# First expert weights, slot table and gathers moved into the attention's block

### What is the reference?

```python
x = x + attention(conditioner(x))                 # x: 32 blocks x 128 tokens x 512
h = adapter_layernorm(x, language)                # cond2
xf = h.reshape(4096, 512)
scores = softmax(xf @ router_w)                   # 8 experts
expert_weights, top_experts = top_k(scores, 2)
for k in range(2):                                # first and second choice
    # up to 512 tokens for each expert, in the order of the tokens
    xe = xf[tok_idx]                              # gather
    ye = gelu(xe @ w1[e]) @ w2[e]                 # 512 -> 2048 -> 512
    out += scatter(ye) * expert_weights[:, k]
x = x + out + bias
```

### What does the change do?

Tiles of the expert phase (both weights, their stage and sums, the gathered rows, the slot table, the identity) and their semaphores are now made ahead of the attention, in a class of their own, and the attention's large tiles are views of them. At the end of the attention's block SyncE loads four weight chunks and the slot table, VectorE and ScalarE prepare two weight pairs, ScalarE applies a Gelu to one column, and GpSimd issues the first four gathers. The expert phase no longer does these things; in its first pass the weights are prepared two pairs ahead. The semaphores of the class are cleared after the expert phase's.

```diff
+class ExpertStart:
+    def __init__(self, nc, ctx, semaphores):
...
+        self.w1 = sb("w1", [P, FC // 2, 7, 2, 2, P], F16)
+        self.w2 = sb("w2", [P, FC, 2, E], F16)
+        self.stage = sb("stage", [P, 4, 2 * E])
+        self.w_sum_area = sb("w_sum_area", [P, 8, 2 * P])
+        self.xg = sb("xg", [P, G, E])
...
+    def gathers(self, pool, tokens, p, e, k):
+        pool.tensor_copy(self.take[:, k, :], self.column(e, k, 0)).then_inc(self.take_done.sem, 1)
+        wait(pool, self.take_done, p, 1)
+        for q in range(G):
+            pool.indirect_dma_start(out=self.xg[:, q, :], out_offset=None, in_=tokens,
+                                    in_offset=bass.IndirectOffsetOnAxis(self.take[:, k, q:q + 1], 0)).then_inc(self.x_in[q].sem, 16)
...
 def attention_phase(...):
-        wq = sb("wq", [P, CH, 2, HD], F16)
-        wk = sb("wk", [P, CH, 2, HD], F16)
-        wv = sb("wv", [P, CH, 2, HD], F16)
+        wk = start.stage[:].rearrange("p c n -> p (c n)").bitcast(F16).rearrange("p (c h n) -> p c h n", c=CH, h=2)
+        wv, wq = (w1_flat[:, i * quarter:i * quarter + quarter].rearrange("p (c h n) -> p c h n", c=CH, h=2) for i in range(2))
...
             def _(sp):
                 setup_sync(sp)
                 run(sp, sync_slot)
+                wait(sp, k_mm, TRIPS - 1, 2 * G)
+                for c in range(4):
+                    sp.dma_start(start.stage[:, c, :], experts[0][c]).then_inc(start.stage_in[c].sem, 16)
+                for stored in slot_out:
+                    wait(sp, stored, TRIPS)
+                sp.dma_start(start.slot_sb[:], slots.rearrange("(p q k e) w -> p q k e w", q=G, k=2, e=EXPERTS)).then_inc(start.slots_in.sem, 16)
...
                 run(act, scalar_slot)
+                wait(act, v_mm, TRIPS - 1, 2 * G)
+                for i in range(2):
+                    start.weight_hi_plain(act, 0, i)
+                    start.weight_hi_sums(act, 0, i)
+                    start.weight_hi_last(act, 0, i)
+                act.activation(hf[:, 0:1], half_pow[:], ACT.Gelu_apprx_tanh)
...
                 run(dve, vector_slot)
+                wait(dve, kv_mm, TRIPS - 1, G)
+                for i in range(2):
+                    start.weight_sums(dve, 0, i)
+                    start.weight_lo_plain(dve, 0, i)
+                    start.weight_lo_rest(dve, 0, i)
...
                 run(pool, pool_slot)
-                for stored in (*sum_out, *tok_out, *slot_out):
+                for stored in (*tok_out, *slot_out):
                     wait(pool, stored, TRIPS)
+                wait(pool, start.slots_in, 1)
+                start.gathers(pool, tokens, 0, 0, 0)
+                for stored in sum_out:
+                    wait(pool, stored, TRIPS)
...
 def pair_at(p, e, k, j):
             if is_first(p):
-                return (e, j + 1, None) if j + 1 < PAIRS else None
+                return (e, j + 2, None) if j + 2 < PAIRS else None
...
+    with ExitStack() as ctx, Semaphores(nc) as semaphores:
+        start = ExpertStart(nc, ctx, semaphores)
+        attention_phase(nc, a["table"], cond_t, ..., out, tokens, slots, start, a["experts"])
+        expert_phase(nc, tokens, a["experts"], out, start)
```

More of the change, by code:

```diff
@@ L23 @@
 L = 8
+EXPERTS, FC = 8, 16
 NL = P // L
@@ L1001, in _, with sb, sem, staged @@
                     pool_trip(pool, i)
+class ExpertStart:
+    def __init__(self, nc, ctx, semaphores):
+        def sb(name, shape, dt=F32):
+            return ctx.enter_context(nc.sbuf_tensor("s_" + name, shape, dt))
+        def sem(name, per=1, step=1):
+            return Signal(semaphores.new("s_" + name), per, step)
+        self.w1 = sb("w1", [P, FC // 2, 7, 2, 2, P], F16)
+        self.w2 = sb("w2", [P, FC, 2, E], F16)
+        self.stage = sb("stage", [P, 4, 2 * E])
+        self.w_sum_area = sb("w_sum_area", [P, 8, 2 * P])
+        self.w_sum = self.w_sum_area[:, 0:4, :]
+        self.xg = sb("xg", [P, G, E])
+        self.ident = sb("ident", [P, P])
+        self.slot_sb = sb("slot_sb", [P, G, 2, EXPERTS, 2], I32)
+        self.take = sb("take", [P, 2, G], I32)
+        self.stage_in = [sem(f"stage_in{i}", FC // 4, 16) for i in range(4)]
+        self.w_sums, self.w_hi, self.w_lo = sem("w_sums", 2 * FC), sem("w_hi", 2 * FC), sem("w_lo", FC // 2)
+        self.slots_in, self.take_done = sem("slots_in", 1, 16), sem("take_done")
+        self.x_in = [sem(f"x_in{q}", 1, 16) for q in range(G)]
+    def staged(self, i, odd):
+        return self.stage[:, (2 * i + odd) % 4, 0:E]
+    def pair_staged(self, eng, e, i):
+        for c in (2 * i, 2 * i + 1):
+            wait(eng, self.stage_in[c % 4], e, c // 4 + 1)
+    def weight_sums(self, dve, e, i):
+        self.pair_staged(dve, e, i)
+        if i >= 1:
+            wait(dve, self.w_lo, e, i)
+        elif e > 0:
+            wait(dve, self.w_lo, e - 1, FC // 2)
+        w_sum = self.w_sum
+        a11, a12 = self.staged(i, 0)[:, 0:2 * P], self.staged(i, 0)[:, 2 * P:E]
+        a21, a22 = self.staged(i, 1)[:, 0:2 * P], self.staged(i, 1)[:, 2 * P:E]
+        dve.tensor_tensor(w_sum[:, 0, :], a21, a22, ALU.add).then_inc(self.w_sums.sem, 1)
+        dve.tensor_tensor(w_sum[:, 2, :], a11, a21, ALU.subtract).then_inc(self.w_sums.sem, 1)
+        wait(dve, self.w_sums, e, 4 * i + 1)
+        dve.tensor_tensor(w_sum[:, 1, :], w_sum[:, 0, :], a11, ALU.subtract).then_inc(self.w_sums.sem, 1)
+        wait(dve, self.w_sums, e, 4 * i + 3)
+        dve.tensor_tensor(w_sum[:, 3, :], a12, w_sum[:, 1, :], ALU.subtract).then_inc(self.w_sums.sem, 1)
+    def sums_in_blocks(self):
+        return self.w_sum.rearrange("p s (c t) -> p s c t", c=2)
+    def weight_hi_plain(self, act, e, i):
+        self.pair_staged(act, e, i)
+        act.activation(self.w2[:, 2 * i, 0, :], self.stage[:, 2 * i % 4, E:2 * E], ACT.Copy, scale=WS).then_inc(self.w_hi.sem, 1)
+        act.activation(self.w1[:, i, 0:2, :, 0, :], self.staged(i, 0).rearrange("p (s c t) -> p s c t", s=2, c=2),
+                       ACT.Copy, scale=WS)
+        act.activation(self.w1[:, i, 2, :, 0, :], self.staged(i, 1)[:, 2 * P:E].rearrange("p (c t) -> p c t", c=2),
+                       ACT.Copy, scale=WS).then_inc(self.w_hi.sem, 1)
+    def weight_hi_sums(self, act, e, i):
+        wait(act, self.w_sums, e, 4 * i + 4)
+        act.activation(self.w1[:, i, 3:7, :, 0, :], self.sums_in_blocks(), ACT.Copy, scale=WS).then_inc(self.w_hi.sem, 1)
+    def weight_hi_last(self, act, e, i):
+        act.activation(self.w2[:, 2 * i + 1, 0, :], self.stage[:, (2 * i + 1) % 4, E:2 * E], ACT.Copy, scale=WS).then_inc(self.w_hi.sem, 1)
+    def low_half(self, dve, dst_hi, dst_lo, src):
+        return dve.scalar_tensor_tensor(dst_lo, src, WS, dst_hi, ALU.mult, ALU.subtract)
+    def weight_lo_plain(self, dve, e, i):
+        wait(dve, self.w_hi, e, 4 * i + 2)
+        self.low_half(dve, self.w1[:, i, 0:2, :, 0, :], self.w1[:, i, 0:2, :, 1, :],
+                      self.staged(i, 0).rearrange("p (s c t) -> p s c t", s=2, c=2))
+        self.low_half(dve, self.w1[:, i, 2, :, 0, :], self.w1[:, i, 2, :, 1, :],
+                      self.staged(i, 1)[:, 2 * P:E].rearrange("p (c t) -> p c t", c=2))
+    def weight_lo_rest(self, dve, e, i):
+        wait(dve, self.w_hi, e, 4 * i + 3)
+        self.low_half(dve, self.w1[:, i, 3:7, :, 0, :], self.w1[:, i, 3:7, :, 1, :], self.sums_in_blocks())
+        self.low_half(dve, self.w2[:, 2 * i, 0, :], self.w2[:, 2 * i, 1, :], self.stage[:, 2 * i % 4, E:2 * E])
+        wait(dve, self.w_hi, e, 4 * i + 4)
+        self.low_half(dve, self.w2[:, 2 * i + 1, 0, :], self.w2[:, 2 * i + 1, 1, :],
+                      self.stage[:, (2 * i + 1) % 4, E:2 * E]).then_inc(self.w_lo.sem, 1)
+    def column(self, e, k, which):
+        return self.slot_sb[:, :, k, bass.ds(e, 1), which]
+    def gathers(self, pool, tokens, p, e, k):
[4 more added lines that the diff above has]
+                                    in_offset=bass.IndirectOffsetOnAxis(self.take[:, k, q:q + 1], 0)).then_inc(self.x_in[q].sem, 16)
@@ L1004, in attention_phase @@
 def attention_phase(nc, table, cond_t, x, WqT, WkT, RF, Wv, Wo, b_out, ffn_bias, lang, A1, A2, rows3,
-                    router, out, tokens, slots):
+                    router, out, tokens, slots, start, experts):
     _, AT = constant_tables()
@@ L1020, in attention_phase @@
         bank = [ctx.enter_context(nc.psum_tensor(f"a_bank{i}", [P, 512], F32)) for i in range(8)]
-        wq = sb("wq", [P, CH, 2, HD], F16)
-        wk = sb("wk", [P, CH, 2, HD], F16)
-        wv = sb("wv", [P, CH, 2, HD], F16)
-        wo = sb("wo", [P, HP, 2, E], F16)
+        w1_flat = start.w1[:].rearrange("p i s c h t -> p (i s c h t)")
+        w2_flat = start.w2[:].rearrange("p f h n -> p (f h n)")
+        quarter = CH * 2 * HD
+        wk = start.stage[:].rearrange("p c n -> p (c n)").bitcast(F16).rearrange("p (c h n) -> p c h n", c=CH, h=2)
```

(81 more changed lines are left out.)

### Where does the old version spend its time?

The page is one execution under the profiler, slowest core; times in us unless marked ns, Lnnn a source line. Parts: engine busy times, 40 slices in busy tenths (PEclk is TensorE's granted clock), DMA queues, the critical chain, the costliest instruction groups (busy, mean ns, idle before and its releaser), DMA issues. The chain is left out here.

```text
span 2979.5 us, 50557 instructions
## 1 busy us (share of the span) xinstructions
PE 2855.3 (96%) x19924; PEld 1688.1 (57%) x19924; DVE 1883.1 (63%) x4159; ACT 1189.0 (40%) x2323; POOL 811.3 (27%) x887
## 2 busy tenths in 40 slices
PE   6999999996999999999997599999999999999998
PEld 3454555543555555555554366666666666666665
DVE  6566666665556556555656576676676767666663
ACT  6343344433433223323322444444454444444441
POOL 2444443433125334334434111101111111111100
PEclk9999999998999999999998799999999999999999
DMA  4000101001423223222222332322232322223221
GB/s 171 29 17 41 43 29 43 15 15 50 186 74 110 83 78 115 76 85 97 90 68 79 115 84 81 82 73 83 71 100 65 92 76 64 72 67 85 71 44 15
DMA packets 72443, 218.45 MB, mean 73 GB/s; under 512 B 14048, under 2 KB 14896, under 8 KB 67472
## 3 DMA queue, kind: packets, MB, share of 16 engines
q1 hardware_dynamic: 36240, 124.62, 11.8%
q0 software_dynamic: 26752, 73.83, 10.3%
q10 hardware_dynamic: 9216, 16.78, 1.5%
HBM read 175.30 MB, written 42.34 MB: 73 GB/s over the span
## 5 line engine op out<-in xcount | busy, mean ns | idle before, releaser
L2049 PE MATMUL e_bank<-e_w,e_hh 128*128 128x512 f16 x3072 | 725.5, 379 | 1.7 <-DVE e_ys L2149 1.4
L2005 PE MATMUL e_bank<-e_xs,e_w 128*128 128x256 f16 x5376 | 655.1, 274 | 15.5 <-DVE e_pre L2178 9.7
L2005 PEld LDWEIGHTS e_bank<-e_xs,e_w 128*128 128x128 f16 x5376 | 527.4, 98 | 150.5 <-DVE e_pre L2178 10.3
L2049 PEld LDWEIGHTS e_bank<-e_w,e_hh 128*128 128x128 f16 x3072 | 299.9, 98 | 285.0 <-DVE e_ys L2149 3.3
L2215 POOL DMA_INDIRECT out_dram<-e_ys,e_give x64 | 101.5, 1586 | 632.1 <-DVE e_ys L2149 618.1
L2137 DVE CAST e_hh<-e_hf 128x512 f16<-128x512 f32 x256 | 109.2, 427 | 152.5 <-ACT e_hf L2107 89.6
L887 POOL TENSOR_TENSOR c_acc<-c_acc,c_lagged 128x448 f32<-128x448 f32 (+6 forms) x224 | 170.8, 762 | 120.5 <-DVE c_lagged L783 105.3
L2139 DVE TENSOR_TENSOR e_hh<-e_hf,e_hh 128x512 f16<-128x512 f32 x256 | 177.3, 693 | 8.8
L86 PE MATMUL a_bank<-a_wk,a_ct 128*128 128x512 f16 x768 | 176.1, 379 | 0.0
L86 PE MATMUL a_bank<-a_wv,a_ct 128*128 128x512 f16 x768 | 175.9, 379 | 0.0
L86 PE MATMUL a_bank<-a_wo,a_ot 128*128 128x512 f16 x768 | 171.0, 379 | 0.7 <-DVE a_ot L1638 0.7
(11 more groups left out here) (277 smaller groups left out, 4906.2 us busy)
## 6 DMA issues: line engine op xcount, KB each, us to landing
e_stage<-in_experts_dram SPq DMA_DIRECT2D x128, 512.0 KB, 4.3
c_xt_in<-in_x_t_dram SPq DMA_DIRECT2D x8, 1024.0 KB, 7.6
c_x_in<-in_x_dram SPq DMA_DIRECT2D x8, 1024.0 KB, 4.9
cond_t<-c_prod_h SPq DMA_DIRECT2D x8, 1024.0 KB, 3.8
a_ct<-cond_t SPq DMA_DIRECT2D x32, 256.0 KB, 4.3
a_xr<-in_x_dram SPq DMA_DIRECT2D x32, 256.0 KB, 3.5
out_dram<-a_xo ACTq DMA_DIRECT2D x32, 256.0 KB, 2.0
tokens<-a_y ACTq DMA_DIRECT2D x32, 256.0 KB, 2.0
```

Of the source, the lines that this page charges most:

```text
L2005: last = pe.matmul(out, w1[:, j, a, c, w, :], xs[:, k, b, c, x, :], start=(start and n == 0), stop=(n == 5), skip_group_check=not start)
L2049: last = pe.matmul(bank[4 + q][:], hh[:, f % 4, a, q * P:q * P + P], w2[:, f, w, :], start=(f == 0 and i == 0), stop=(f == FC - 1 and i == 2))
```

### How fast was the old version?

| what | before |
|---|---|
| median of 3 runs | 2980.05 us (2979.5 to 2984.59) |
| profiled execution, its span | 2981.28 us, 2979.5 us |
| TensorE busy | 2855.3 us, 96% |
| TensorE busy from 1630 to 1640, 1640 to 1650, 1650 to 1660, 1660 to 1670 us | 3.21, 0.00, 2.20, 4.45 us of 10 |
| granted clock of TensorE in those four stretches | 0.50 |
| TensorE's wait for the first gather | 20.06 us |

### What was expected?

A serial hand-over, not TensorE's work, was taken to bound the kernel where the change acts. Gains of some 3 us less 1.5 us for clearing gave about 1.5 us net: 2978.5 us, between 2974 and 2982 (within 0.2%: 0.83).

### Faster or slower?

The kernel needs nearly the same time, 0.22% less.

The changed kernel took 2973.82 us (median of 20 runs), the kernel before 2980.14 us in as many. The ratio is 0.9978, with a 95% interval of 0.9971 to 0.9984: about 6.3 us faster. The runs of one kernel spread widely (2968.43 to 2978.63 us after, 2976.76 to 2984.59 us before). The profiled spans are 2973.8 us and 2979.5 us.

The account below looks back on a forecast made before the run.

Parts of the forecast that it names:

- The mechanism of the hand-over: Attention's end to expert block: GpSimd's spans swap places, gathers' landing is hidden, all 16 transposes follow the barrier, ending 1.2 us earlier.
- GpSimd's steps would swap places and not overlap: At the hand-over: 1640.78 + 4.66 + 5.2 + 7.83 = 1658.5 until the expert block begins.
- The dearer course that the prediction named: Block's end also waits for gathers to land, 4.2 us after the last issue; second clearing costs 3 us; about 2983 us.
- 4.66 us would pass again from the table read to the first gather: At the hand-over: slot table read to first gather's issue keeps its 4.66 us when moved ahead of the block's end.
- The transposes: After the barrier: all 16 run there, eight taking 1.97 us, and end near 1662.4.
- early expert weights ran under the wait for the gathers before and so are worth nothing at the hand-over: At the hand-over: early weights fill VectorE and ScalarE while GpSimd is busy, worth nothing there.
- the prepared pair and the early table load give some 2 us in the first pair: First pair of products: prepared second pair removes a 1.43 us wait; the 1.28 us table load, done earlier, gives perhaps 0.5 us.
- nothing else in the expert phase changes: Expert phase after the first pair of products: the prediction named no gain there.
- clearing the shared semaphores would cost 1.5 us at the end: Span's end: shared tiles' semaphores cleared after the expert block's, with one more barrier; repeated part estimated at 1.5 us.

### Why was the prediction wrong?

The prediction was a net gain of 1.5 us, to 2978.5 us, most likely within 0.2% of the kernel before; measured was 2973.82 us, a gain of 6.3 us or 0.22%, just under the stated range. The mechanism of the hand-over was read rightly, but its size was not, one gain outside it was missed, and the cost at the end was set too high.

**The main cause of the gain** is a shorter hand-over from the attention to the experts: 24.53 us instead of 27.72 us from the last slot scatter to the first weight product, 3.2 us, of which 2.0 us come from reading the slot table when no weight loads run beside it. The second cause works without the first: the second weight pair is prepared before TensorE needs it, which takes 2.1 us out of the end of the first pass and 0.9 us out of its start. With two pairs prepared ahead but nothing moved out of the expert phase, the kernel took 2977.34 us against 2980.88 us for the kernel before (ratio 0.999, 0.9981 to 0.9999). With two early pairs but late gathers it took 2977.45 us; with early gathers but one early pair, 2975.82 us. None of them reaches the 2973.82 us of both. The ratio with one early pair (0.9989, 0.998 to 0.9998) overlaps the ratio of both (0.9978, 0.9971 to 0.9984), so what the second pair adds there rests on the traces.

**That GpSimd's steps would swap places and not overlap: right.** The 7.83 us of landing and block end came back as 1.19 and 6.65 us, and the four gathers took 5.29 us to issue, where 5.2 us were reckoned. The dearer course that the prediction named, a block's end that also waits for the gathers to land, did not come: the two parts make 7.84 us.

**That 4.66 us would pass again from the table read to the first gather: this step failed.** It took 2.68 us. The number of the kernel before was taken over as if it belonged to the read, but it was that of a read beside four loads of 512 KB of weights. The view of the DMA issues has the landing of the table at 3.8 us before and 1.8 us after, which the change brings about by having those loads done long before:

```profile
e_slot_sb<-slots POOLq DMA_DIRECT2D x1, 64.0 KB, 3.8
```

```profile
s_slot_sb<-slots SPq DMA_DIRECT2D x1, 64.0 KB, 1.8
```

With the read issued by GpSimd in the changed kernel it was 2.69 us, so it was not the queue. Beside the loads the table's first packet started 2.6 us after the issue, when 100 packets of weights had started ahead of it, and without loads 1.3 us after it; a packet took 0.16 us beside the loads and 0.20 us without. So the read waited behind the traffic. The Trainium skill, "DMA: Bandwidth & Descriptors", section "Latency and other measured facts", says that the time of an access to HBM grows with the load on it. The landings of 1.8 and 3.8 us go that way, but as the packets themselves took no longer, this trace does not show that rule at work. The same table of the Trainium skill gives a first byte after about 1 us for GpSimd's path and 0.6 us for the other. Without loads the first packet started 1.3 us after GpSimd's issue and 1.0 us after SyncE's, which agrees in direction, while the first gather followed after 2.69 and 2.68 us. This step alone was 2.0 us too dear. The transposes ran in 3.65 us instead of the 3.94 us that were reckoned.

**That early expert weights ran under the wait for the gathers before and so are worth nothing at the hand-over: right for their computing, wrong for their transfers.** VectorE had ended the first pair's weights at 1658.87, 4.7 us before the last transpose ended. But the loads lengthened the table read by 2 us, and by one comparison the gathers besides: with the gathers late but the first four weight chunks loaded early, so that four loads ran beside them instead of six, it was 8.59 us from the first gather's issue to the last transpose's end (1654.00 to 1662.59), where it was 10.29 us in the kernel before (1653.28 to 1663.57).

**That the prepared pair and the early table load give some 2 us in the first pair: right in size, in part by luck.** From the first product to the second pair's it was 10.98 us instead of 12.75 us, 1.77 us less. These are TensorE's lines of the kernel before:

```profile
1667.52 6.64 PE L2005 MATMUL e_bank<-e_xs,e_w 128*128 128x256 f16 x36 [3.95 <-DVE e_xs L1983]
1678.03 0.81 PE L2005 MATMUL e_bank<-e_xs,e_w 128*128 128x256 f16 x6 [3.87 <-DVE e_pre L2178]
```

The early table load gave 0.58 us where 0.5 us were put: the first Gelu now starts 0.03 us after its input, where it started 0.62 us after it, and the wait of 3.87 us fell to 3.29 us. The prepared pair gave 0.87 us where 1.43 us were put, since TensorE now waits 0.56 us for a Gelu at the same place. The other 0.33 us lie in the first products, 6.31 us instead of 6.64 us, which is the granted clock. With the gathers late, but weights and table load early, the same stretch took 12.39 us, as these products took 7.03 us and the next six 1.44 us.

**That nothing else in the expert phase changes: this step failed, by leaving out the end of the first pass.** The prediction's sum had no term for it. In the first pass one pair of weights is prepared under each pair of products. Before, this lasted until the seventh of the eight pairs and collided with the work on the rows of the second pass; TensorE waited 0.59, 0.21, 1.14 and 0.21 us:

```profile
1732.56 0.83 PE L2005 MATMUL e_bank<-e_xs,e_w 128*128 128x256 f16 x6 [0.59 <-DVE e_pre L2178]
1734.90 3.45 PE L2005 MATMUL e_bank<-e_xs,e_w 128*128 128x256 f16 x30 [0.21 <-DVE e_w L1929]
1744.03 0.83 PE L2005 MATMUL e_bank<-e_xs,e_w 128*128 128x256 f16 x6 [1.14 <-DVE e_pre L2178]
1746.37 3.45 PE L2005 MATMUL e_bank<-e_xs,e_w 128*128 128x256 f16 x30 [0.21 <-DVE e_w L1929]
```

With a head start of two pairs it ends one pair earlier, and only the 0.59 us stay, in the changed kernel:

```profile
1728.66 0.83 PE L2054 MATMUL e_bank<-e_xs,s_w 128*128 128x256 f16 x6 [0.59 <-DVE e_pre L2229]
```

From one start of the second layer to the next it was 10.91 and 11.47 us there before (1727.27, 1738.18, 1749.65), and 10.53 and 9.76 us after (1723.37, 1733.90, 1743.66). From TensorE's first matmul with the second weights to VectorE's first scaled copy of the pass's result it took 75.60 us instead of 77.70 us. In all kernels with two pairs prepared ahead it was 75.60 or 75.61 us, in both with one pair 77.69 or 77.70 us: 2.1 us that no term of the sum held.

**That clearing the shared semaphores would cost 1.5 us at the end: this step failed by its size.** From the last scatter's issue to the span's end it was 9.88 us before and 10.16 us after; in four variants of the two kernels it was 9.92 to 10.28 us, and 10.07 us in the one among them that clears only once. The cost is 0.4 us at most and lost in that spread.

**What stays open.** From the last slot scatter on, the trace's difference is 8.31 us, and 1.57 us of it lie in the matmuls of the first two pairs themselves: some 0.3 us in the first pair, as told above, and 1.25 us in the second, whose matmuls take 6.36 us before and 5.10 us after. Before, the second pair starts at half the clock (0.50 from 1680 to 1681 us), and the clock is back at full between 1686 and 1687 us. In the changed kernel it starts at full (0.94 from 1677 to 1678 us), falls to half, and is back at full between 1681 and 1682 us. In the stretches below, the columns are the stretch in us, busy times by engine, granted clock, DMA share and GB/s; first the kernel before, then the changed one.

```profile
1681.00:1683.00 2.00, 2.00 (x11) 1.40 (x10) 1.71 (x5) 0.38 (x1) 0.00 (x0) 0.50 0.80 221
1683.00:1685.00 2.00, 2.00 (x12) 1.42 (x10) 0.42 (x1) 0.38 (x1) 0.00 (x0) 0.50 0.74 303
1685.00:1687.00 2.00, 2.00 (x12) 1.36 (x11) 0.34 (x1) 0.38 (x1) 0.00 (x0) 0.69 0.00 0
```

```profile
1677.00:1679.00 2.00, 1.44 (x9) 1.07 (x9) 1.97 (x5) 0.57 (x3) 0.00 (x0) 0.72 0.00 0
1679.00:1681.00 2.00, 2.00 (x12) 1.38 (x11) 1.93 (x5) 0.65 (x2) 0.00 (x0) 0.50 0.50 166
1681.00:1683.00 2.00, 2.00 (x17) 1.57 (x16) 0.66 (x2) 0.38 (x1) 0.00 (x0) 0.92 0.88 354
```

In all six kernels the clock fell during TensorE's wait of 3.3 to 3.9 us in the first pair or up to 2 us behind it; in the kernel before the wait ended at 1678.03 and the clock fell between 1679 and 1680 us (0.72). From the second pair to the second layer it then took 4.86 us with one early pair and 4.36 to 5.15 us in the kernels with two, so the early pair does not explain it. Over both pairs the matmuls took 13.64 us before, 11.13 us with two pairs prepared in the expert block, and 12.07 to 13.62 us in the kernels with early weights. In the one with 13.62 us, which gathers late, the clock had risen in the transposes (0.83 from 1662 to 1663 us) and fallen again in the wait behind them (0.50 from 1666 us), before the first product. Whether the change shortens the slow stretch or whether it falls differently in each execution was not settled. By the traces, the change is worth 8.3 us from the last slot scatter on, or 6.7 us without the clock's part, less 0.28 us at the end; the medians say 6.3 us, with an interval of 4.8 to 8.6 us (0.16% to 0.29% of 2980.14 us). The trace's 8.0 us net are 6.5 us more than the 1.5 us forecast: 2.0 us are the table read, 2.1 us the end of the first pass, 1.2 us the end of the span, and 1.25 us the clock in the second pair.

### What carries over to other kernels?

A latency read from a trace belongs to the traffic beside it: before a small read is moved, look at what the DMA engines carried at that moment, and at what they will carry at its new place. When work is prepared one step further ahead, follow it to the end of the loop as well: the head start removes the first wait, and it also removes the last step of preparation, which may have run into the work for the next round. A hand-over of one percent of the span is worth its own sum, step by step from one fixed event, because the whole runs here spread by more than the change.

### What did the runs show that was not expected?

The 64 KB table landed in 1.8 to 2.0 us without weight loads beside it, whichever engine issued it, and in 3.8 to 3.9 us when GpSimd issued it beside them. When SyncE issued it just ahead of them it took 3.8 us too, with its last eight packets right behind 24 KB of instructions that were loaded over the same DMA engines.

The end of a block costs GpSimd 6.5 to 6.65 us after its last gather was issued, while VectorE's last instruction may come 1.37 us before the next block; so, by an estimate from these two numbers, the other engines have some 5 us there. The kernel in which VectorE worked until those 1.37 us had 0.55 us more idle time at GpSimd than the kernel before.

The four gathers were issued in 5.29 us in the changed kernel (1647.08 to 1652.37), where one issue took 1.41 us. With one weight pair beside them it was 4.79 us (1644.55 to 1649.34). But it was 4.79 us with two pairs as well (1647.29 to 1652.08), in the kernel whose table GpSimd reads, so the second pair is not shown to be the cause.
